# Layer 1's expert FFN: side rows loaded between the experts, and all of their guarding on VectorE

## What was changed

Tile 3 is issued behind expert 5 in the layer norm's block, tile 4 behind expert 7, tile 5 behind expert 9 as before. GpSimd guards nothing. VectorE guards (1,1) at the end of layer 1's attention, (2,0) to (5,0) ahead of the hidden products of experts 2 to 8, (5,1) during layer 2's queries, and (6,0), (6,1), (7,0), (7,1) behind layer 2's score tiles 0, 1, 2 and 3.

```diff
-GUARDS_POOL = (HT - 3,)
 SIDE_EARLY = 3
+SIDE_FFN = HT - 3
...
     def sync_tokens_side(sp):
-        for t in range(SIDE_EARLY, HT - 2):
-            load_bias(sp, t, t)
         load_mask(sp, 0, 0)
         load_mask_T(sp, 0)
         load_bias(sp, HT - 2, HT - 2)
...
-    def guard_bias(v, t, part=None):
+    def guard_bias(v, t, h):
         v.wait_ge(side_of(t), 16)
...
-    def guard_bias_pool(pool, t):
...
# layer 2's queries
-            P.guard_bias(v, HT - 2, 0)
+            P.guard_bias(v, SIDE_FFN, 1)
...
-    GUARDS_AT = {0: (HT - 2, 1), 1: (HT - 1, 0), 2: (HT - 1, 1)}
+    GUARDS_AT = {0: (HT - 2, 0), 1: (HT - 2, 1), 2: (HT - 1, 0), 3: (HT - 1, 1)}
...
# the end of layer 1's attention
             move_inverse(B - 1)
+            if upcoming:
+                upcoming.guard_bias(v, 1, 1)
             scale(B - 1)
...
# layer 1's FFN
     def loads(sp):
         load_late(sp, 0, EXPERTS_NEXT)
+        upcoming.load_bias(sp, SIDE_EARLY, SIDE_EARLY)
...
-            load_late(sp, EXPERTS_NEXT, EXPERTS1 - EXPERTS_EARLY)
+            load_late(sp, EXPERTS_NEXT, EXPERTS_NEXT + 2)
+            upcoming.load_bias(sp, SIDE_EARLY + 1, SIDE_EARLY + 1)
+            load_late(sp, EXPERTS_NEXT + 2, EXPERTS1 - EXPERTS_EARLY)
+            upcoming.load_bias(sp, SIDE_FFN, SIDE_FFN)
             upcoming.sync_tokens_side(sp)
...
-        @block.gpsimd
-        def _(pool):
-            upcoming.guard_bias_pool(pool, GUARDS_POOL[0])
...
-            upcoming.guard_bias(v, 1, 1)
             routing()
             LAG = 4
-            guarded = [(t, i) for t in range(2, GUARDS_POOL[0] + 1) for i in range(len(upcoming.halves(t, False)))]
+            guarded = [(t, h) for t in range(2, SIDE_FFN + 1) for h in range(2)][:-1]
```

More of the change, by code:

```diff
@@ L1178, in attention_context @@
         P.fside_in = [sem(f"bias_in{i}") for i in range(HT - SIDE_EARLY + 1)]
-        P.fside_steps, P.late_steps = sem("fside_steps"), sem("fside_late_steps")
+        P.fside_steps = sem("fside_steps")
     def side_of(t):
@@ L1204, in sync_tokens_side @@
         load_bias(sp, HT - 1, HT - 1)
-    SHARED = GUARDS_POOL[0]
-    def halves(t, on_pool):
-        return (0, 1) if t != SHARED else (0,) if on_pool else (1,)
-    def guard_bias(v, t, part=None):
+    def guard_bias(v, t, h):
         v.wait_ge(side_of(t), 16)
[L1215 to L1227, removed]
-    def guard_bias_pool(pool, t):
[L1231 to L1238, removed]
+        do = Steps(v, P.fside_steps, 2 * (2 * t + h))
+        x = P.fside[:, t, h * KEYS // 2:(h + 1) * KEYS // 2]
+        clamped = k.tmp_all[0:TP, 0:KEYS // 2]
+        do(v.tensor_scalar(clamped, x, CLAMP, -CLAMP, ALU.min, ALU.max))
+        do(v.scalar_tensor_tensor(out=x, in0=x, scalar=float("-inf"), in1=clamped, op0=ALU.is_ge, op1=ALU.mult))
     def load_pos(sp, n):
@@ L1437, in pool_step @@
             nearest(pool, n, n, t - 1)
-    P.load_mask, P.load_mask_T, P.load_bias, P.halves = load_mask, load_mask_T, load_bias, halves
+    P.load_mask, P.load_mask_T, P.load_bias = load_mask, load_mask_T, load_bias
     P.sync_loads, P.sync_lay, P.tensor, P.scalar, P.vector, P.pool = sync_loads, sync_lay, tensor, scalar, vector, pool_step
     P.raw_masks = raw_masks
-    P.guard_bias, P.guard_bias_pool, P.guarded_on_pool = guard_bias, guard_bias_pool, guarded_on_pool
+    P.guard_bias = guard_bias
     P.take_tokens_side, P.sync_tokens_side = take_tokens_side, sync_tokens_side
@@ L1831, in rows @@
                         do(v.tensor_scalar(low[:, u:u + 1], low[:, u:u + 1], -CLAMP, None, ALU.add))
-                if biased and first and t in GUARDS_POOL:
-                    v.wait_ge(P.late_steps, P.guarded_on_pool(t))
                 if biased and first and 1 <= t <= B:
@@ L1973, in _ @@
                 turned_mask(0)
-                for t in GUARDS_POOL[1:]:
-                    P.guard_bias_pool(pool, t)
             for b in range(B):
```

## The computation

```python
x = x + tanh(g_ffn[1])   * L1_ffn(layernorm(x), ...)       # 2 shared + 8 experts, top 2 of 8
x = x + tanh(g_xattn[2]) * L2_xattn(layernorm(x), ctx, ctx, mask, fside, ...)

def _L1_ffn_ref(x, router_w, expert_bias, w1, w3, w2, sw1, sw3, sw2):
    _ffn = lambda x, w1, w2, w3: silu(x @ w1.T) * (x @ w3.T) @ w2.T
    shared = sum of _ffn over the 2 shared experts
    rw, sel = top_k(x @ router_w.T + expert_bias, 2);  combine = softmax(rw) on the chosen experts
    return sum over experts of combine[:, e] * _ffn(x, w1[e], w2[e], w3[e]) + shared

def _L2_xattn_ref(Q, K, V, mask, attn_bias, ...):
    bias = clip(_nan_clamp(attn_bias), -1e4, 1e4)           # the "side" tensor: 16 heads x 56 x 1500
    logits = q @ k.T * scale + bias
    logits = where(mask == 0, -1e4, logits);  probs = softmax(logits)
    ...
```

## The kernel as it stood

| | before |
|---|---|
| time, median of 3 runs | 554.91 us (552.49 to 558.46) |
| the profiled execution | 560.95 us, span 559.2 us |
| spans of the eight cores | 549.3 to 559.2 us |
| VectorE busy in the span | 394.2 us (71%) |
| TensorE busy in the span | 417.2 us (75%) |
| GpSimd busy in the span | 190.6 us (34%) |
| DMA share, 260 to 285 us | 0.99 to 1.04 |

### Profiler output for the unedited kernel

The page is one execution under the profiler, slowest core; times in us unless marked ns, Lnnn a source line. Parts: engine busy times, 40 slices in busy tenths (PEclk is TensorE's granted clock), DMA queues, the critical chain, the costliest instruction groups (busy, mean ns, idle before and its releaser), DMA issues. The chain is left out here.

```text
span 559.2 us, 10352 instructions; the slowest of 8 cores (549.3 to 559.2 us)
## 1 busy us (share of the span) xinstructions
PE 417.2 (75%) x3911; PEld 274.3 (49%) x3911; DVE 394.2 (71%) x906; ACT 280.2 (50%) x490; POOL 190.6 (34%) x211
## 2 busy tenths in 40 slices
PE   7999999994527777966565999953557788888824
PEld 3556765752213645755553777832344334454401
DVE  2574666976657896895687958643356899999954
ACT  3436334443324976753133789642526576546611
POOL 4318223620001523500050010000445799768810
PEclk9888867886555998995785799985758899999975
DMA  8503940197000077504997000009495997590000
GB/s 233 162 2 55 121 74 2 31 125 173 0 1 1 2 132 90 146 2 132 258 191 171 2 25 1 2 1 274 73 114 119 118 110 88 66 102 4 1 0 5
DMA packets 14398, 44.84 MB, mean 80 GB/s; under 512 B 2554, under 2 KB 2794, under 8 KB 14236
## 3 DMA queue, kind: packets, MB, share of 16 engines
q1 hardware_dynamic: 14348, 44.18, 44.6%
HBM read 25.10 MB, written 0.06 MB: 45 GB/s over the span
## 5 line engine op out<-in xcount | busy, mean ns | idle before, releaser
L2780 ACT ACTIVATE probs<-ps 125x896 f32<-125x896 f32 x48 | 43.9, 914 | 31.9 <-PE ps L2735 31.6
L2802 DVE TENSOR_REDUCE top<-ps 125x16 f32<-125x896 f32 x48 | 51.9, 1082 | 7.4 <-PE ps L2719 7.4
L2855 POOL TENSOR_TENSOR folded<-probs 125x448 f32<-125x448 f32 x48 | 54.4, 1134 | 7.5 <-ACT probs L2780 6.2
L2735 PE MATMUL ps<-own_head,minus_top_T 128*128 128x448 bf16 x96 | 27.1, 365 | 6.6 <-ACT minus_top_T L2772 6.6
L828 POOL TENSOR_TENSOR scores<-scores,inverse 128x448 f32<-128x448 f32 x16 | 15.7, 982 | 45.9 <-DVE inverse L793 45.9
L377 ACT ACT_TABLE_LOAD x17 | 21.8, 1283 | 18.3 <-PEq L1614 11.6
L1845 DVE CUSTOM_DVE_ANT_0 parts_region<-ps,l2a_fside,l2a_row_floor 112x1000 f32<-112x1000 f32 x16 | 20.1, 1259 | 14.2 <-PE ps L1651 14.0
L2719 PEld LDWEIGHTS ps<-q_blocks,k_rows 128*128 128x128 bf16 x384 | 24.0, 99 | 11.8 <-DMA k_rows<-k_parts 2.4
L710 ACT ACTIVATE scores<-scores 128x448 f32<-128x448 f32 x16 | 9.2, 577 | 40.8 <-DVE scores L783 40.8
L2814 DVE TENSOR_REDUCE sums<-folded 125x16 f32<-125x448 f32 x48 | 29.1, 607 | 0.3 <-POOL folded L2855 0.3
L2749 PE MATMUL ps<-probs,v_scaled 125*32 125x224 f32 x384 | 28.0, 367 | 1.2 <-POOL v_scaled L2865 1.2
(11 more groups left out here) (418 smaller groups left out, 1146.7 us busy)
## 6 DMA issues: line engine op xcount, KB each, us to landing
k_rows<-parts_region SPq DMA_DIRECT2D x48, 187.5 KB, 15.7
k_rows<-k_parts SPq DMA_DIRECT2D x48, 187.5 KB, 10.2
l2a_fside<-in_fside SPq DMA_DIRECT2D x5, 656.2 KB, 17.5
experts<-in_experts SPq DMA_DIRECT2D x8, 384.0 KB, 7.5
parts_region<-in_ctxT SPq DMA_DIRECT2D x4, 750.0 KB, 12.3
l2a_fside<-in_fside SPq DMA_DIRECT2D x1, 1968.8 KB, 11.6
k_rows<-in_pack_l1a SPq DMA_DIRECT2D x2, 752.0 KB, 16.2
ctx<-in_ctxT SPq DMA_DIRECT2D x2, 750.0 KB, 9.4
```

The source lines that it names most:

```text
L2735: ins = pe.matmul(heads(pair_of(m)[:, a, :]), minus_T[:, m % SLOTS_S].rearrange("p a n -> p (a n)"), own_head[:, a * HEADS // 2:(a + 1) * ...
L2780: act.activation(pr[:, m % RING, :].rearrange("p (a n) -> p a n", a=2), pair_of(m)[0:CH], ACT.Exp).then_inc(exped, 1)
L2802: v.tensor_reduce(top[:, m % FOLD_RING, :].rearrange("p (a h) -> p a h", a=2), pair_of(m)[0:CH].rearrange("p a (h q) -> p a h q", q=S), X, ...
L2855: pool.tensor_tensor(folded[:, m % FOLD_RING, :].rearrange("p (h q) -> p h q", h=HEADS), z[:, :, 0:S // 2], z[:, :, S // 2:S], ALU.add).th ...
```

## On the chip

The kernel now needs 0.93% less time.

Timed against the kernel before on one chip, 14 runs of each, the changed kernel takes 550.66 us (547.36 to 554.52) and the kernel before 556.75 us (552.41 to 561.18). The ratio is 0.9907 with an interval of 0.988 to 0.9933, so the change saves 5.2 us (3.7 to 6.7) of 556.75.

The account below looks back on a forecast made before the run. Layer 1's FFN was taken as set by VectorE, waiting behind the loads, with tile 5's landing setting its end after the change. 4.7 us less there and 1.0 us more in layer 2 gave 3.7 less: 551.3 us, range 548.5 to 554.5.

Parts of the forecast that it names:

- VectorE's wait for tile 3: Layer 1's FFN: VectorE waits 5.00 us for side tile 3 before expert 4's product; loaded earlier, tile 3 should be there.
- one for tile 5: Layer 1's FFN: VectorE comes to (5,0) near 279 us and waits; about 2 us of the 5 come back.
- tile 5 lands when it did before: Layer 1's FFN: the bytes ahead of tile 5 are the same, so it still lands at about 281.0 us.
- 3.05 us follow its guard: End of layer 1's FFN: after tile 5's guard of 1.5 us, the rest takes 3.05 us as before.
- 4.7 was forecast: Layer 1's FFN ends at about 285.6 us instead of 290.3: 4.7 us less, slowed guards included.
- The slowed guards: Layer 1's FFN: the last guard takes 0.54 + 2.39 us, undisturbed 0.55 + 0.94; gain counted within the 4.7 us.
- The half at the end of layer 1's attention: Guard (1,1) goes into a VectorE wait of 1.63 us there and costs about nothing.
- Its old place gained nothing: Old place of guard (1,1): removing it there gains nothing, since tile 5 sets the stage's end.
- The fourth guard behind a score tile: Layer 2's scores: adds 1.5 us of VectorE where 0.47 us was spare; TensorE waits for score banks, 1.0 us more.
- The queries: Layer 2's queries: the guard half placed there replaces one of the same size.
- The way to no gain: Layer 1's FFN: tile 5 lands some 4 us later, FFN ends near 290, layer 2 loses 1.0 us: 556.0 us; no separate chance.

## Review

### Why the forecast was right, and where its sizes were off

A guard is the clamping of one half of a side tile, two instructions of VectorE; (5,0) is the first half of tile 5.

**The main cause: the load order took away a wait of VectorE.** The forecast said that VectorE's wait for tile 3 sets layer 1's FFN, and that with tile 3 loaded earlier the stage would end behind the landing of tile 5 instead. Before the change all eight late experts stood ahead of side tile 3 in SyncE's queue, and VectorE, whose program order puts the guard of tile 3 ahead of expert 4's product, waited for it: 5.00 us on the profile's slowest core, 1.50 to 5.00 us over the cores. With the order of the loads changed and nothing else, the kernel took 561.28 us where the kernel before took 564.85 us (ratio 0.9943, 0.9902 to 0.9984), and the FFN 29.05 us instead of 33.92 in the mean over the cores: 3.6 us less of waits for side tiles and 1.45 us less of slowed guards, of which 0.2 us came back elsewhere in the stage. With the guards moved and the old order kept, it took 564.41 us (ratio 0.9984, 0.995 to 1.0018), with waits of 1.69 to 6.77 us for tile 3. The forecast had this step right. That the order alone is worth time is shown; that it is worth more than the guards' new places is likely but not shown, since the two intervals overlap. What the guards add to the new order was not timed beside it.

**The wait comes back in part as one for tile 5.** The forecast said that tile 5 lands when it did before, since the bytes ahead of it are the same, that VectorE waits about 2 us for it, and that 3.05 us follow its guard. After the change VectorE waits 1.68 us there, and from the guard's end to the last addition it takes 273.34 - 270.29 = 3.05 us. The landing is where the slowest core gave more than forecast: 23.98 us after the FFN's first instruction before (281.00 - 257.02), 22.97 us after the change (268.76 - 245.79). That is 1.0 us earlier, and so the FFN is 5.7 us shorter on the slowest cores where 4.7 was forecast. Over all cores it is not so clear: before, GpSimd began its half, which marks the landing, at 22.65 us on average, and in the changed kernel VectorE's guard of (5,0) began at 22.85 us. The mean of the FFN fell by 4.60 us, as forecast. The same moment came at 23.0 us in the second trace of before and at 22.0 us in the changed kernel without the guard behind score tile 3, both on the experiments' chip. Whether the new order brings tile 5 in earlier, or these are differences between executions, stays open. Not in the forecast is a wait for tile 4, 0.30 to 1.23 us on five of the eight cores; it costs nothing, since VectorE then waits for tile 5 on all eight (1.07 to 2.28 us).

The Trainium skill, page "DMA: Bandwidth & Descriptors", section "Queues, rings and completion order", says that SyncE's transfers use one queue row and that each DMA engine takes its descriptors in ring order. The traces agree as far as they show it: on the slowest core tile 3 came 18.28 us after the FFN's first instruction before (275.30 - 257.02), and behind four experts fewer it was there by 12.27 us (258.06 - 245.79).

**The slowed guards.** While GpSimd guarded its half of tile 5, VectorE's second guard instruction took 1.42 and 2.39 us instead of 0.94, and the forecast took this gain with the rest. In the changed kernel all of them take 0.94 us. That is 0.48 + 1.45 = 1.93 us on each of the eight cores. With the guards moved alone, the FFN took 30.84 us instead of 33.92 on the same chip, and the whole gained nothing measurable. The Trainium skill, page "SBUF — State Buffer", section "SBUF: two separate sides", says that VectorE with two SBUF inputs and GpSimd reading SBUF hold a shared pair of ports one at a time, each for a whole instruction. The slowed instruction has two SBUF inputs. The 2.39 us agree: it began at 284.85 us, ended at 287.24 us, 0.80 us after GpSimd's multiply, which ran from 284.25 to 286.44. So do 1.42 us in the trace with the order of loads alone changed: that instruction ended at 283.31 us on core 5, 0.79 us after GpSimd's first pass (281.35 to 282.52). The 1.42 us of the kernel before do not fit, since that instruction ended at 283.67 us and GpSimd's at 284.16 by the same trace, where spans on GpSimd are rough. Timelines of VectorE and of GpSimd on core 1 of the kernel before:

```profile
282.25 1.42 DVE L1223 SCALAR_TENSOR_TENSOR l2a_fside<-l2a_fside,tok_tmp 112x750 f32<-112x750 f32 x1
```

```profile
281.89 2.27 POOL L1237 TENSOR_SCALAR l2a_fside<-l2a_fside 112x750 f32<-112x750 f32 x1
284.25 2.19 POOL L1238 TENSOR_TENSOR l2a_fside<-l2a_fside,scratch 112x750 f32<-112x750 f32 x1
```

**The half at the end of layer 1's attention.** The forecast put it into a wait of 1.63 us at no cost. Its two instructions and their gap take 1.5 us, and on the slowest core the copy after them starts with no idle time. The wait was 1.07 to 1.63 us over the cores, so up to 0.4 us of it was not hidden on the others. Its old place gained nothing, as forecast, since VectorE waits for tile 5 behind it.

**The fourth guard behind a score tile.** The forecast had 1.0 us more, and that is what it costs: with that guard left out score tiles 3 and 4 stand 2.59 us apart instead of 3.58, on every core. Yet the means from score tile 0 to 8 grew by 31.09 - 29.64 = 1.45 us. The rest is a wait that the forecast did not see. The stage now begins earlier, and on four of the eight cores VectorE stood ahead of score tile 2 for the second batch's key rows. The other four cores, the slowest among them, took 30.72 us in the mean, 1.08 us more than before. The timelines of VectorE in the changed kernel, on cores 0, 1, 5 and 7:

```profile
286.96 1.26 DVE L1815 CUSTOM_DVE_ANT_0 parts_region<-ps,l2a_fside,l2a_row_floor 112x1000 f32<-112x1000 f32 x1 [0.83 <-DMA k_rows<-parts_region]
```

```profile
289.63 1.26 DVE L1815 CUSTOM_DVE_ANT_0 parts_region<-ps,l2a_fside,l2a_row_floor 112x1000 f32<-112x1000 f32 x1 [1.59 <-DMA k_rows<-parts_region]
```

```profile
290.95 1.26 DVE L1815 CUSTOM_DVE_ANT_0 parts_region<-ps,l2a_fside,l2a_row_floor 112x1000 f32<-112x1000 f32 x1 [1.48 <-DMA k_rows<-parts_region]
```

```profile
289.02 1.26 DVE L1815 CUSTOM_DVE_ANT_0 parts_region<-ps,l2a_fside,l2a_row_floor 112x1000 f32<-112x1000 f32 x1 [1.42 <-DMA k_rows<-parts_region]
```

The forecast did not see either what the new places of tiles 6 and 7's guards are worth. With the loads reordered and the guards left where they were, (7,0) waits 0.68 to 2.70 us for tile 7 on seven of the eight cores, and score tiles 0 to 8 take 31.38 us. With these guards one score tile later, none waits for it. The one guard more and the wait for key rows cost about as much as the waits that the shift avoids.

**The sum.** The forecast was 3.7 us less, 551.3 us with the median of 554.91 us then known (554.91 - 3.7 is 551.2). The stages add up to 3.5 us in the means over the cores, and the timed runs say 5.2 us (3.7 to 6.7): 556.75 against 550.66 us. That 550.66 lies within 0.7 us of the forecast time is in part luck: the kernel before took 1.8 us more in the fuller measurement, and the saving was 1.5 us larger. The step that is mis-sized on the side of too little is the FFN: 4.7 us forecast, 4.6 in the mean, 5.7 on the slowest cores, 6.4 between the kernel before (33.92) and the changed kernel without the guard behind score tile 3 (27.48) on the experiments' chip. How much of the 1.5 us between stages and timed runs it explains stays open. The queries were taken as unchanged and came out 0.4 us shorter. The way to no gain, tile 5 landing 4 us later, did not come about.

### What to carry to other kernels

When a consumer stands in program order behind a load, look at what is ahead of that load in its queue: moving it up among loads that are needed later costs nothing in bytes, and what comes back is the wait for the last load that the stage needs. Here that could be worked out, to about 1 us, from when it landed before. A stage that becomes shorter starts its successor before the successor's own transfers have landed, so the waits there have to be looked at too, and the work that needs the last transfer put back a place. An engine that takes work over should do it in its waits: the half guard at layer 1's end was nearly free, and the same half guard behind a score tile cost 1.0 us.

### What the runs showed of the hardware

- The same kernel differed between two sets of executions by more than the change is worth: the kernel before took 556.75 us beside the changed kernel and 564.85 us beside the experiments. On average over the cores the FFN began at 242.06 us in one trace and at 253.86 us in another, with the same code ahead of it, and TensorE's granted clock went with it. The stages that VectorE and DMA set repeat far better: in the two traces of the kernel before the FFN took 33.26 and 33.92 us and score tiles 0 to 8 took 29.64 and 29.73 us. So two such profiles can be compared stage by stage; their spans can't.
- The twelve down matmuls that end the FFN took 1.67 us on core 1 of the kernel before and 2.87 us on core 0, both in one execution. On core 0 the granted clock was 0.57 from 281.50 to 285.00 us, so mostly at 1.2 GHz. It had been 1.00 from 275 to 280 us, in which TensorE was busy for 3.11 us, and TensorE was idle for 2.02 us just ahead of these matmuls. Core 1 had an idle time of 2.03 us there too and kept 1.00 from 285 to 291 us, so this idle time is not what tells the two cores apart. On core 0 the last three additions wait 0.34 to 0.50 us each for TensorE, and the stage ends 1.04 us later. Timelines of TensorE on core 1 and on core 0, and the windows of core 0 (busy time of each engine, granted clock, DMA share, GB/s):

```profile
288.07 1.67 PE L2057 MATMUL ps<-experts,hidden 128*112 128x128 f32 x12 [2.03 <-DVE x_tok L2105]
```

```profile
281.77 2.87 PE L2057 MATMUL ps<-experts,hidden 128*112 128x128 f32 x12 [2.02 <-DVE x_tok L2105]
```

```profile
275.00:280.00 5.00, 3.11 (x25) 2.79 (x24) 4.90 (x8) 0.93 (x3) 4.83 (x3) 1.00 1.03 203
281.50:285.00 3.50, 2.87 (x12) 2.58 (x12) 2.06 (x7) 0.16 (x1) 0.00 (x0) 0.57 1.00 166
```
